# Routing inputs of a graph network: two node tiles in one instruction, VectorE's list spread over three pairs, tables written in place

**Trace summary.** How to read it: one execution, slowest core, us unless ns; L and a number is a source line. 1 busy time by engine, 2 the same in 40 slices (tenths; PEclk the granted TensorE clock), 3 DMA queues, 4 the chain that set the end, 5 groups by cost and what they waited for, 6 DMA issues and landing times. The chain is left out here.

```text
span 11123.9 us, 198804 instructions
## 1 busy us (share of the span) xinstructions
PE 8229.2 (74%) x53827; PEld 6671.1 (60%) x53827; DVE 7265.0 (65%) x15470; ACT 4434.5 (40%) x10425; POOL 6272.2 (56%) x6342
## 2 busy tenths in 40 slices
PE   0000559999988779999897799997952888877699
PEld 0000447777767567777685577776841666665587
DVE  6801568888855678888665788886655666655222
ACT  0000335555522456556323466564210555544122
POOL 0777756666645757777456577774532666654000
PEclk9999989999989989999899899998975777766899
DMA  1101356677621467777213577774112222277101
GB/s 36 23 2 34 124 161 199 198 203 201 176 59 42 151 186 213 212 213 213 78 48 112 175 211 212 215 212 124 48 57 71 38 37 38 38 31 26 40 27 47
DMA packets 948241, 1259.80 MB, mean 113 GB/s; under 512 B 400958, under 2 KB 695998, under 8 KB 947428
## 3 DMA queue, kind: packets, MB, share of 16 engines
q0 software_dynamic: 340992, 682.02, 26.5%
q1 hardware_dynamic: 469460, 516.42, 15.1%
q10 hardware_dynamic: 137616, 59.45, 2.0%
HBM read 1118.24 MB, written 306.23 MB: 128 GB/s over the span
## 5 line engine op out<-in xcount | busy, mean ns | idle before, releaser
L996 POOL DMA_INDIRECT attend_kv<-kv_table,attend_stage x2048 | 2048.1, 1000 | 929.7 <-issue 849.9
L1668 POOL DMA_INDIRECT flash_gb<-h_table,flash_stage x1120 | 1060.5, 947 | 638.3 <-issue 430.2
L996 POOL DMA_INDIRECT attend_first_kv<-kv_table,attend_first_stage x1024 | 1024.2, 1000 | 557.8 <-issue 521.0
L1185 PE MATMUL attend_sums_ps<-attend_kv,attend_to_node 128*128 128x264 f32 x4096 | 1118.6, 419 | 32.0 <-DVE attend_kv L1113 21.8
L161 POOL DMA_INDIRECT gnn_edges<-gnn_rec_kept,gnn_pos_kept x832 | 884.1, 1063 | 283.3 <-issue 269.7
L1694 DVE TENSOR_REDUCE flash_big<-flash_spread_ps 128x4 f32<-128x1024 f32 x560 | 673.4, 1223 | 373.9 <-PE flash_spread_ps L1862 371.4
L1185 PEld LDWEIGHTS attend_sums_ps<-attend_kv,attend_to_node 128*128 128x128 f32 x4096 | 775.2, 199 | 181.1 <-issue 48.3
L1175 PE MATMUL attend_q_ps<-attend_qs,attend_to_edge 128*128 128x256 bf16 x6144 | 820.8, 287 | 73.7 <-ACT attend_to_edge L1136 73.5
L1175 PEld LDWEIGHTS attend_q_ps<-attend_qs,attend_to_edge 128*128 128x128 bf16 x6144 | 617.2, 104 | 256.5 <-issue 101.7
L1023 DVE TENSOR_REDUCE attend_sg<-attend_kv 128x32 f32<-128x1024 f32 x512 | 624.6, 1220 | 55.4
L1019 DVE TENSOR_TENSOR attend_kv<-attend_q_ps,attend_kv 128x1024 f32<-128x1024 f32 x512 | 621.4, 1214 | 34.6 <-DMA attend_kv<-kv_table,attend_stage 34.6
(11 more groups left out here) (501 smaller groups left out, 19860.3 us busy)
## 6 DMA issues: line engine op xcount, KB each, us to landing
kv_table<-project_kp SPq DMA_DIRECT2D x100, 780.0 KB, 3.6
group_sums<-attend_acc SPq DMA_DIRECT2D x512, 132.0 KB
attend_to_edge<-gnn_rows SPq DMA_DIRECT2D x256, 256.0 KB
kv_table<-project_first_kp SPq DMA_DIRECT2D x50, 780.0 KB, 3.6
flash_to_edge<-gat_rows SPq DMA_DIRECT2D x140, 256.0 KB, 3.2
group_sums<-attend_first_acc SPq DMA_DIRECT2D x256, 132.0 KB, 3.1
attend_first_to_edge<-gnn_rows SPq DMA_DIRECT2D x128, 256.0 KB, 4.5
attend_kv<-kv_table,attend_stage POOLq DMA_INDIRECT x2048
```

The lines of the kernel that those rows point to most:

```text
L996: pool.indirect_dma_start(out=kv[r][:, t, :], out_offset=None, in_=k.KT, in_offset=bass.IndirectOffsetOnAxis(ap=stage[r][:, t:t + 1], axis=0),
L1185: op = T_.matmul(sums_ps[:, a, 0:AW], to_node[r][:, t, :], kv[r][:, t, D:KV], start=(t % B == 0), stop=(t % B == B - 1))
L1668: pool.indirect_dma_start(out=gb[r][:, t * HROW:(t + 1) * HROW], out_offset=None, in_=k.HT, in_offset=bass.IndirectOffsetOnAxis(ap=stage[r ...
```

**Old kernel.**

| what | value |
| --- | --- |
| median of 3 runs | 11131.08 us (11115.55 to 11141.92) |
| the profiled execution | 11125.57 us, its span 11123.9 us |
| busy: TensorE, VectorE, ScalarE, GpSimd | 8229.2, 7265.0, 4434.5, 6272.2 us |
| first instruction of the stage, first store of the table | 8229.20 and 8570.82 us from the span's start |
| VectorE busy in 8250 to 8550 us | 184.68 of 300 us |
| TensorE busy there, granted clock | 66.47 us, 0.50 |
| GpSimd and ScalarE busy there | 55.27 and 16.39 us |
| the 16 DMA engines there | 25% busy, 79 GB/s |

**Task.**

```python
# end of the graph part, with the residual around it
x = x + (_layer_norm(x_graph, out_g, out_b))         # D = 256
# start of the routed part
xn = _layernorm(x)
h = (xn @ W_gat).reshape(M, 4, 4)                    # heads x experts
a_src = (h * att_src).sum(-1)
a_dst = (h * att_dst).sum(-1)
e = leaky_relu(a_src[src] + a_dst[dst])              # 131072 edges: later stages
...
```

**Change tried.**

`og`, `ob`, `xt`, `x0`, `y`, `x2`, `xn` hold two tiles side by side, and elementwise operations, loads, stores, copies and the root work on both at once; the statistics stay one instruction a tile. VectorE's step `n` now holds the first norm's moments of pair `n+1`, the first norm, residual and second moments of pair `n`, the table of pair `n-1`, and the second norm's application of pair `n`. The table is written straight into `h_all`; `tab` is gone. Signals count pairs instead of tiles, and the loops are unrolled by two, with pieces of two and three steps before and behind them.

```diff
--- before.py
+++ after.py
@@ -1458,19 +1458,22 @@
 def route_inputs(nc, k):
     PAIRS = NODE_TILES // 2
     with Phase(nc, "inputs") as f:
         wg = f.sb("wg", [P, 2, GW])
         att = f.sb("att", [P, 2, GW])
-        og, ob = f.sb("og", [P, D]), f.sb("ob", [P, D])
-        xt, x0, y, x2, xn = (f.pair(n, [P, D]) for n in ("xt", "x0", "y", "x2", "xn"))
-        xT, tab, prod = f.pair("xT", [P, 2, P]), f.pair("tab", [P, ROW]), f.pair("prod", [P, 2, GW])
+        og, ob = f.sb("og", [P, 2, D]), f.sb("ob", [P, 2, D])
+        xt, x0, y, x2, xn = (f.pair(n, [P, 2, D]) for n in ("xt", "x0", "y", "x2", "xn"))
+        xT, prod = f.pair("xT", [P, 2, 2, P]), f.sb("prod", [P, 2, 2, GW])
         left = f.sb("left", [P, 2, NODE_TILES, GH])
         split, tables = f.dma_sem("split"), f.dma_sem("tables")
-        norm1, norm2 = Norm(nc, k, f, "norm1"), Norm(nc, k, f, "norm2")
-        xT_ps, h_ps = f.ps("xT_ps", [P, 2, 4, P]), f.ps("h_ps", [P, 2, 512])
+        norm1, norm2 = PairNorm(nc, k, f, "norm1"), PairNorm(nc, k, f, "norm2")
+        xT_ps, h_ps = f.ps("xT_ps", [P, 2, 2, 2, P]), f.ps("h_ps", [P, 2, 512])
         weights, loaded = f.dma_sem("weights"), f.dma_pair("loaded")
         stored = f.store_pair("stored")
+        opened = f.sem("opened")
         ready, normed, turned, copied, product, tabled = (f.sem(x) for x in ("ready", "normed", "turned", "copied", "product", "tabled"))
         f.start()
         with nc.Block() as block:
@@ -1479,67 +1482,66 @@
                 sp.dma_start(wg[:], k.W_gat.rearrange("(c p) n -> p c n", p=P)).then_inc(weights, 16)
                 for n, w in enumerate((k.att_src, k.att_dst)):
                     sp.dma_start(att[:, n, :], w.rearrange("(a h) e -> a (h e)", a=1).to_broadcast([P, GW])).then_inc(weights, 16)
-                sp.dma_start(og[:], k.out_g.rearrange("(a n) -> a n", a=1).to_broadcast([P, D])).then_inc(weights, 16)
-                sp.dma_start(ob[:], k.out_b.rearrange("(a n) -> a n", a=1).to_broadcast([P, D])).then_inc(weights, 16)
-                with sp.Fori(0, PAIRS, 1) as i:
-                    for g in range(2):
-                        s = i * 2 + g
-                        sp.wait_ge(ready, s + 1)
-                        sp.dma_start(xt[g][:], rows_of(k.X, s)).then_inc(loaded[g], 16)
-                        sp.dma_start(x0[g][:], rows_of(k.XP, s)).then_inc(loaded[g], 16)
+                for g in range(2):
+                    sp.dma_start(og[:, g, :], k.out_g.rearrange("(a n) -> a n", a=1).to_broadcast([P, D])).then_inc(weights, 16)
+                    sp.dma_start(ob[:, g, :], k.out_b.rearrange("(a n) -> a n", a=1).to_broadcast([P, D])).then_inc(weights, 16)
+                def body(st):
+                    n, r = st.n(), st.slot()
+                    sp.wait_ge(ready, f.at(ready, n, back=2))
+                    sp.dma_start(xt[r][:], pair_of(k.X, n)).then_inc(loaded[r], 16)
+                    sp.dma_start(x0[r][:], pair_of(k.XP, n)).then_inc(loaded[r], 16)
+                steps(sp, PAIRS, 2, 0, 0, body)
             @block.gpsimd
             def _(pool):
-                with pool.Fori(0, PAIRS, 1) as i:
-                    for norm in (norm1, norm2):
-                        for g in range(2):
-                            norm.root(pool, g, i * 2 + g)
+                def body(st):
+                    if st.real(1):
+                        norm1.root(pool, st.slot(1), st.n(1))
+                    if st.real():
+                        norm2.root(pool, st.slot(), st.n())
+                steps(pool, PAIRS, 2, 1, 0, body)
             @block.vector
             def _(dve):
                 V = nc.vector
-                dve.wait_ge(weights, 16 * 5)
-                with dve.Fori(0, PAIRS, 1) as i:
-                    for g in range(2):
-                        dve.wait_ge(loaded[g], i * 32 + 32)
-                        norm1.moments(dve, g, xt[g][:])
-                    for g in range(2):
-                        norm1.apply(dve, g, i * 2 + g, y[g][:], xt[g][:])
-                    dve.drain()
-                    for g in range(2):
-                        V.tensor_tensor(y[g][:], y[g][:], og[:], ALU.mult)
-                    dve.drain()
-                    for g in range(2):
-                        V.tensor_tensor(y[g][:], y[g][:], ob[:], ALU.add)
-                    dve.drain()
-                    for g in range(2):
-                        dve.wait_ge(stored[g], i * 32 + 16)
-                        V.tensor_tensor(x2[g][:], y[g][:], x0[g][:], ALU.add).then_inc(ready, 1)
-                    dve.drain()
-                    for g in range(2):
-                        norm2.moments(dve, g, x2[g][:])
-                    for g in range(2):
-                        norm2.apply(dve, g, i * 2 + g, xn[g][:], x2[g][:])
+                dve.wait_ge(weights, 16 * 7)
+                def body(st):
+                    if st.real(1):
+                        r = st.slot(1)
+                        dve.wait_ge(loaded[r], st.turn(1) * 32 + 32)
+                        norm1.moments(dve, r, xt[r])
+                    if st.real():
+                        n, r = st.n(), st.slot()
+                        norm1.apply(dve, r, n, y[r], xt[r])
+                        dve.drain()
+                        V.tensor_tensor(y[r][:], y[r][:], og[:], ALU.mult)
+                        dve.drain()
+                        V.tensor_tensor(y[r][:], y[r][:], ob[:], ALU.add)
+                        dve.drain()
+                        dve.wait_ge(stored[r], st.turn() * 32 + 16)
+                        V.tensor_tensor(x2[r][:], y[r][:], x0[r][:], ALU.add).then_inc(ready, 1)
+                        dve.drain()
+                        norm2.moments(dve, r, x2[r])
+                    if st.real(-1):
+                        n = st.n(-1)
+                        dve.wait_ge(product, f.at(product, n))
+                        row = k.h_all[:, ds(n * 2, 2), 0:GW]
+                        V.tensor_copy(row, h_ps[:, :, 0:GW]).then_inc(tabled, 1)
+                        dve.drain()
+                        for a in range(2):
+                            V.tensor_tensor(prod[:, a, :, :], row, att[:, a, :].unsqueeze(1).to_broadcast([P, 2, GW]), ALU.mult)
+                        dve.drain()
+                        V.tensor_reduce(k.h_all[:, ds(n * 2, 2), GW:ROW], prod[:, 0, :, :].rearrange("p g (h e) -> p g h e", e=EXPERTS), AX.X, ALU.add)
+                        V.tensor_reduce(k.dst_term[:, ds(n * 2 * GH, 2 * GH)].rearrange("p (g h) -> p g h", h=GH),
+                                        prod[:, 1, :, :].rearrange("p g (h e) -> p g h e", e=EXPERTS), AX.X, ALU.add)
+                    if st.real():
+                        n, r = st.n(), st.slot()
+                        norm2.apply(dve, r, n, xn[r], x2[r])
                         dve.drain().then_inc(normed, 1)
-                    for g in range(2):
-                        s = i * 2 + g
-                        dve.wait_ge(product, s + 1 + CREDIT)
-                        V.tensor_copy(tab[g][:, 0:GW], h_ps[:, g, 0:GW])
-                    dve.drain()
-                    for g in range(2):
-                        V.tensor_tensor(prod[g][:], tab[g][:, 0:GW].unsqueeze(1).to_broadcast([P, 2, GW]), att[:], ALU.mult)
-                    dve.drain()
-                    for g in range(2):
-                        s = i * 2 + g
-                        pr = prod[g][:].rearrange("p a (h e) -> p a h e", e=EXPERTS)
-                        V.tensor_reduce(tab[g][:, GW:ROW], pr[:, 0, :, :], AX.X, ALU.add)
-                        V.tensor_reduce(k.dst_term[:, ds(s * GH, GH)], pr[:, 1, :, :], AX.X, ALU.add)
-                    dve.drain()
-                    for g in range(2):
-                        s = i * 2 + g
-                        V.tensor_copy(k.h_all[:, ds(s, 1), 0:ROW].rearrange("p a r -> p (a r)"), tab[g][:])
-                    dve.drain().then_inc(tabled, 1)
-
+                steps(dve, PAIRS, 2, 1, 1, body)
+                dve.drain()
                 table = k.h_all[:].rearrange("p n r -> p (n r)").bitcast(BF16).rearrange("p (n x) -> p n x", n=NODE_TILES)
                 def high(x):
@@ -1558,41 +1560,40 @@
             @block.tensor
             def _(pe):
                 T = nc.tensor
-                pe.wait_ge(weights, 16 * 5)
-                with pe.Fori(0, PAIRS, 1) as i:
+                pe.wait_ge(weights, 16 * 7)
+                def body(st):
+                    n, r = st.n(), st.slot()
+                    pe.wait_ge(normed, f.at(normed, n))
+                    pe.wait_ge(copied, f.at(copied, n, back=2))
                     for g in range(2):
-                        s = i * 2 + g
-                        pe.wait_ge(normed, s + 1 + CREDIT)
-                        pe.wait_ge(copied, s + 1)
                         for half in range(2):
-                            op = T.transpose(xT_ps[:, g, half, :], xn[g][:, half * P:(half + 1) * P], k.ident[:])
```

(37 more changed lines are left out.)

**Forecast.** The prediction took a load to bound the routing inputs' loop at 9.2 us: 25 x (13.33 - 9.2) = 103 us saved, 3 and 5 us given back, net 95 us; forecast 11036 us, range 11008 to 11068.

**Effect.** The kernel now needs 1.3% less time.

| what | before | after |
| --- | --- | --- |
| median | 11128.17 us (4 runs) | 10984.0 us (4 runs, 10977.56 to 11004.68) |
| ratio | | 0.9873, 95% interval 0.9855 to 0.9892 |
| span of the profiled execution | 11123.9 us | 10976.5 us |
| stage: first load's issue to the issue of the table's store | 341.6 us | 214.3 us (8240.41 to 8454.66) |
| the table's store, up to the edges' first instruction | 21.2 us | 21.2 us |

The kernel got 144 us faster, by the ratio 141 us with an interval of 120 to 161. The two profiled executions differ by 147.4 us: the stage that was changed gives 127.3, the edges' stage behind it 29.7, and the part ahead of it, which has the same code, takes 11.2 us more. That last figure is scatter: in the eight profiled executions of this document, all with the same code ahead of the stage, the stage begins between 8227.6 and 8240.4 us.

A forecast was written before the change was run, and what follows sets the result against it.

The forecast's parts named there:

- the shift: In VectorE's list for the routing inputs: other pairs' work fills its waits, about 3.8 us a pair.
- pair instructions: In VectorE's work on the routing inputs: with the dropped table copy they save an estimated 1.1 us a pair.
- VectorE's own work: In the routing inputs' loop: some 9.5 us a pair before; VectorE alone would need 8.4 us after.
- The load: Load of pair n+2, started when x2 of pair n is done: 4.5 us, bounding the loop at 9.2 us.
- The step for size: In a pair's second transfer: 512 KB instead of 256 KB, near 295 GB/s, takes 0.9 us more.
- start and tail: Around the loop, given back: longer weight and first loads 3 us, fill and last pair's exposed table 5 us.
- The strongest way to no gain: In the loop: loads, stores and issue collide, ready to loaded 8.7 us, loop 13.4, kernel 11140 us; given little chance.

**Why the gain was larger than predicted.**

**The main cause: the shift, as forecast.** The forecast said that VectorE waits in every pass for the products and roots of the same pair, and that moving its list over three pairs fills those waits. It does. With the changed kernel's pair instructions and in-place tables but VectorE's list in the old order, the kernel took 11153.72 us against 11152.55 us before, and its stage 342.4 us against 341.6: no gain. The changed kernel, which differs from it by the shift, has a stage of 214.3 us, 128 us less. With the shift but VectorE's elementwise and table instructions one a tile the kernel took 11027.54 us, ratio 0.9889, and the stage 229.5 us. So 112 of the stage's 127 us were had without those merged instructions. The shift quite alone was not run: that kernel still had pair loads, pair signals and the statistics of two tiles together.

By the means of a pass, 13.33 us before and 7.99 after: 3.2 us are waits behind roots and matmul that are filled (2 x 0.44 + 1.68 + 0.68), 2.0 us are less work of VectorE's own (9.5 to 7.5 us), and 0.1 us is a smaller gap at the step's start.

**What the forecast did not see about pairs.** It put their saving at 1.1 us of VectorE's work a pass. Without the shift they save nothing: in the old order VectorE's wait behind the matmul rose from 59.0 to 100.7 us and each root's wait from about 0.44 to 0.81 us a pass. Roots and products together held VectorE for 3.2 us a pass before and for 5.6 us in the old order with pairs (2 x 0.81 + 4.02). The timelines show transposes, copy and matmul of one tile no longer running beside VectorE's work on the other.

**VectorE's own work: mis-sized.** The forecast put it at 8.4 us a pass. In the changed kernel the mean pass is 7.99 us with 0.50 us of wait and gap, so 7.5 us. From the start of the moments to x2, the sum of tile and residual, the forecast had 4.7 us, and 4.34 us were measured in the mean (8359.69 - 8355.39 = 4.30 in one pass). One 128x512 addition takes 692 ns where two of 128x256 took 0.76 us. The Trainium skill, "VectorE: DVE Perf Modes", section on the TRN2 errata, gives (N+151)/0.96 ns for an fp32 `tensor_tensor`, 691 ns for N = 512; the trace agrees. The forecast's saving named elementwise instructions and the table's copy and not the moments, the mean and variance of each row: for a pair they took 1.73 us when each tile had its own chain of statistics, drain, aggregate and drain (8395.91 to 8397.64), and 1.32 us with the two tiles' instructions behind each other and shared drains (8355.39 to 8356.71), in each of the two norms.

**The load: the failing step.** The forecast let a load bound the loop at 9.2 us where VectorE alone needed 8.4: 4.5 us from x2 until VectorE can go on, made of 0.7 us up to the second load's issue, 2.94 us for 256 KB and 0.9 us for the 256 KB more of a pair. Measured, it was 3.65 us in the mean: 0.65 us up to the second issue (8359.69 to 8360.34) and 3.0 us from there with 512 KB. What was wrong is the 2.94 us. They were read off the stage's start, where the weights and the next tile's loads shared the queue, 0.82 MB in all from 8229 to 8239 us; in the middle of the stage the last packet of a pair's loads ended 1.8 us after the second issue with 256 KB (all but the first two pairs' loads halved) and 2.6 us with 512 KB. The step for size, 0.8 us, was close to forecast. A load did close the loop, but by little: with the loads halved the gap ahead of the moments fell by only 0.17 us a pass, to 0.33, and the stage by 4.2 us; with the moments moved behind all other work but the second norm's application the stage fell by the same 4.2 us. The forecast had 0.8 us for it. The Trainium skill, "DMA: Bandwidth & Descriptors", section "Anatomy of one DMA", gives for a transfer started by GpSimd about 2.0 us fixed and bytes/436e3 us on top; by that 256 KB more would be 0.6 us, an estimate. The loads here are started by SyncE, two for each pair, and the packets give 0.8 us, which decides.

**The sum.** The forecast was 103 us for 25 passes, less 8 us for start and tail, so 95 us. The mean pass was 7.99 us, which makes 25 x 5.34 = 133.5 us, and start and tail cost 6.2 us (133.5 - 127.3), near the forecast. The two mis-sized terms (0.85 us of load, 0.36 us of VectorE's work ahead of x2, 1.21 us a pass) make 30 us of the miss of 32, 127.3 against 95.

**Beyond the stage.** The rest, up to the measured 144 us (120 to 161 by the ratio), is not in the stage, and the forecast took all behind it as unchanged. In the profiled executions the edges' stage, whose code is the same, took 1682.7 us after the changed stage and 1712.4 us before. Some of that may come with a short stage ahead: every kernel with a short stage gained 10 to 23 us more than its stage did, the changed kernel in a second series 137.1 us for 126.9 us of stage, while a kernel whose stage was padded to 376.5 us lost 32.6 us for 34.9 us of stage. But each excess for which there are several runs lies within its interval, so the effect is likely and not shown, and its cause is open. The granted clock in the first 300 us of the edges' stage was 0.73 in its quickest execution and 0.67 in its slowest; no run tells cause from effect there.

**The strongest way to no gain,** loads and stores colliding until the loop is 13.4 us again, did not happen: from x2 until VectorE went on it was 3.65 us and not 8.7, and the loads' queue was busy in 19.3% of the engines' time.

**What to carry to other kernels.**

Merging two tiles into one instruction shortens an engine's own work but lengthens each handover, and where the engine waits for the result of the same step the two can cancel to nothing: shift the list first, then merge. When two limits are nearly as long as each other (here VectorE's own work and the load, within 0.2 us), taking one away buys only the distance to the next. A load's time is to be read from a place where nothing stands ahead of it in its queue.

**What was not expected of the hardware.**

A gap stays ahead of VectorE's first instruction of a step although its load has long landed, 0.21 and 0.48 us by turns (7.0 us in 21 passes with halved loads). A wait of that size that the profile puts down to a DMA can be mostly not the DMA's: in the changed kernel 0.33 of 0.50 us were not, by the run with halved loads. The root of two columns takes GpSimd 0.69 to 0.84 us, against 0.54 to 0.71 us for one column, so the pair costs hardly more than the tile. The edges' stage of unchanged code took from 1682.7 to 1736.3 us in these profiles, more than most changes of a few instructions are worth.
